# A two-layer graph network on one core: the last edge stage over edges ordered by destination tile, without accumulating scatters

### What is the reference?

```python
h = relu(layernorm(x))                                     # layer 0
res = x_child[dst] - (relu(h[src] @ W1 + b1) @ W2 + b2)    # indices past 6249 take the last child
agg = segment_sum(res, src, N) / max(count(src), 1)
x = x + layernorm(h + agg @ Wu + bu) * gamma + beta
h = relu(layernorm(x))                                     # layer 1
msg = l2_normalize(concat([h[src], edge_attr], axis=1))    # 192 numbers an edge
agg = segment_sum(msg, dst, N) / max(count(dst), 1)
x = x + l2_normalize(agg @ W.T + b)
```

### What was edited?

A new stage "order" after the first edge stage sorts the edges into 392 buckets of 128 destination nodes: counts of each tile by one-hot matmuls, running sums over tiles, and, per unit, a transposed one-hot, an equality matrix of the tile by matmul, a mask of earlier edges and the row number (`rec_rows`). It also draws up the plan of 784 steps, each a pair of one tile of ordered edges and one bucket of nodes.

In "up", GpSimd scatters each edge's record (64 attributes, `src`, `dst`) to its place in the new table `rec`, with four indirect DMAs a unit that don't accumulate; two of GpSimd's elementwise operations go to VectorE (the gamma product joins the subtraction, x1 is one more operation of four parts), the squares go to ScalarE, and the zeros for `sum1` go.

In l1, records are loaded in order, `node_msg` is gathered by `src`, lengths are summed on ScalarE, and messages are 194 wide (128 projected, one length, 64 attributes, a one for the count). Each of the 784 steps is one comparison on VectorE (`hots`), one fp32 matmul, and one VectorE addition of the result from PSUM to the bucket's sums in a ring; finished units are stored with plain DMAs. The edge projection and the division by the count move to "out", which reads 194-wide rows and gets four transposes, four matmuls and a ScalarE copy a unit.

```diff
+RW = EC + 2
+MW = TW + EC + 1
+RAW = TW + RW
+HI, LO = -(-NP // (2 * UNIT)), 2 * G
+STEPS = 2 * TILES
+TURN = 16
+HALF = TURN // 2
+AHEAD = 4
+RING = 16
+KCOLS = 7
+assert STEPS % TURN == 0 and P * KCOLS >= STEPS + AHEAD and 2 * UNIT * HI == NP
...
-        sum0, sum1, x1 = table("sum0", ROWS, D), table("sum1", ROWS, D), table("x1", NP, D)
+        sum0, sum1, x1 = table("sum0", ROWS, D), table("sum1", NP, MW), table("x1", NP, D)
+        rec = table("rec", NP, RW)
+        starts, turn_rows = table("starts", HI, LO, I32), table("turn_rows", P, KCOLS + 1)
...
+            @block.vector
+            def _(dve):
+                dve.wait_ge(dst_in, 16)
+                nc.vector.tensor_scalar(half_i[:, :], dst_q[:, :], 10, None,
+                                        ALU.logical_shift_right).then_inc(key_step, 1)
+                nc.vector.tensor_scalar(lo_i[:, :], dst_q[:, :], 7, G, ALU.logical_shift_right,
+                                        ALU.bitwise_and).then_inc(key_step, 1)
+                dve.wait_ge(key_step, 1)
+                nc.vector.tensor_copy(hi_b[:, :], half_i[:, :]).then_inc(key_step, 1)
+                dve.wait_ge(key_step, 3)
+                nc.vector.tensor_scalar(half_i[:, :], dst_q[:, :], G - 1, None,
+                                        ALU.bitwise_and).then_inc(key_step, 1)
+                dve.wait_ge(key_step, 4)
+                nc.vector.tensor_tensor(lo_b[:, :], lo_i[:, :], half_i[:, :], ALU.add).then_inc(key_step, 1)
+                dve.wait_ge(consts, 1)
+                dve.wait_ge(key_step, 5)
+                for c in range(7):
+                    t = slice(c * HOT, (c + 1) * HOT)
+                    nc.vector.tensor_tensor(
+                        hot_lo[:, t, :], iota_lo[:, :].unsqueeze(1).broadcast_to([P, HOT, LO]),
+                        lo_b[:, t].unsqueeze(2).broadcast_to([P, HOT, LO]), ALU.is_equal)
+                    nc.vector.tensor_tensor(
+                        hot_hi[:, t, :], iota_hi[:, :].unsqueeze(1).broadcast_to([P, HOT, HI]),
+                        hi_b[:, t].unsqueeze(2).broadcast_to([P, HOT, HI]), ALU.is_equal).then_inc(hi_hot, 1)
...
+                nc.vector.tensor_tensor_scan(
+                    first[:, 1:LO * TILES + 1], no_counts[:, :].broadcast_to([HI, LO * TILES]),
+                    counts[:, :, :].rearrange("h l t -> h (l t)"), 0.0, ALU.add, ALU.add).then_inc(summed, 1)
+                dve.wait_ge(offset_ready, 1)
+                nc.vector.tensor_copy(offset[:, :], ps_cnt[0:HI, 0:1]).then_inc(row_step, 1)
+                dve.wait_ge(summed, 1)
+                dve.wait_ge(row_step, 1)
+                nc.vector.tensor_scalar(first_i[:, :, :].rearrange("h l t -> h (l t)"), first[:, 0:LO * TILES],
+                                        offset[:, 0:1], None, ALU.add).then_inc(placed, 1)
...
+                for c in range(UNITS // OU):
+                    dve.wait_ge(ranked, (c + 1) * OU)
+                    nc.vector.tensor_tensor(
+                        spots[:, c % 2, :, :, :],
+                        spot_banks[c % 2][:, 0:OU * G * 2 * LO].rearrange("p (t a l) -> p t a l", a=2, l=LO),
+                        hot_lo[:, c * OU * G:(c + 1) * OU * G, :].unsqueeze(2).broadcast_to([P, OU * G, 2, LO]),
+                        ALU.mult).then_inc(spot_used, 1)
+                    dve.wait_ge(spot_used, c + 1)
+                    nc.vector.reduce_sum(row_f[:, c * OU * G:(c + 1) * OU * G], spots[:, c % 2, :, :, :].rearrange(
+                        "p t a l -> p t (a l)"), mybir.AxisListType.X).then_inc(row_step, 1)
...
+            @block.tensor
+            def _(pe):
+                for t in range(TILES):
+                    if t % HOT == 0:
+                        pe.wait_ge(hi_hot, t // HOT + 1)
+                    ins = nc.tensor.matmul(count_banks[t // BT][0:HI, t % BT * LO:(t % BT + 1) * LO],
+                                           hot_hi[:, t, :], hot_lo[:, t, :], start=True, stop=True)
+                    if t % BT == BT - 1 or t == TILES - 1:
+                        ins.then_inc(counted, 1)
...
+                def turn(u):
+                    if u > 1:
+                        pe.wait_ge(turned_out, u - 1)
+                    for k in range(G):
+                        ins = nc.tensor.transpose(
+                            turn_banks[u % 2][:, :].bitcast(BF16)[0:HI, k * P:(k + 1) * P],
+                            hot_hi[:, u * G + k, :], ident_b[:, :])
+                    ins.then_inc(turned, 1)
+
+                def same(u):
+                    if u > 1:
+                        pe.wait_ge(masked, u - 1)
+                    bank = same_banks[u % 2]
+                    nc.tensor.matmul(bank[:, :], ident_b[:, :], flat(later[:, :, :]), start=True, stop=False)
+                    pe.wait_ge(turned_out, u + 1)
+                    for k in range(G):
+                        of = hi_t[:, u % 4, k * P:(k + 1) * P]
+                        ins = nc.tensor.matmul(bank[:, k * P:(k + 1) * P], of, of, start=False, stop=(k == G - 1))
+                    ins.then_inc(same_ready, 1)
+
+                def rank(u):
+                    if u % OU == 0 and u >= 2 * OU:
+                        pe.wait_ge(spot_used, u // OU - 1)
+                    if u == 0:
+                        pe.wait_ge(placed, 2)
+                    pe.wait_ge(masked, u + 1)
+                    for k in range(G):
+                        t = u * G + k
+                        at = spot_banks[u // OU % 2][:, (t % (OU * G)) * 2 * LO:(t % (OU * G) + 1) * 2 * LO]
+                        nc.tensor.matmul(at, hi_t[:, u % 4, k * P:(k + 1) * P],
+                                         first_b[:, :, :, t].rearrange("h a l -> h (a l)"), start=True, stop=False,
+                                         skip_group_check=True)
+                        ins = nc.tensor.matmul(at[:, 0:LO], mask[:, u % 2, k * P:(k + 1) * P], hot_lo[:, t, :],
+                                               start=False, stop=True, skip_group_check=True)
+                    ins.then_inc(ranked, 1)
+
+                for u in range(UNITS + 2):
+                    if u < UNITS:
+                        turn(u)
+                    if 0 <= u - 1 < UNITS:
+                        same(u - 1)
+                    if 0 <= u - 2:
+                        rank(u - 2)
+
+            @block.scalar
+            def _(act):
+                for c, bank in enumerate(count_banks):
+                    n = min(BT, TILES - c * BT)
+                    act.wait_ge(counted, c + 1)
+                    nc.scalar.copy(counts[:, :, c * BT:c * BT + n], bank[0:HI, 0:n * LO].rearrange(
+                        "h (t l) -> h l t", l=LO)).then_inc(count_out, 1)
+                for u in range(UNITS + 1):
+                    if u < UNITS:
+                        if u > 3:
+                            act.wait_ge(ranked, u - 3)
+                        act.wait_ge(turned, u + 1)
+                        nc.scalar.copy(hi_t[:, u % 4, :], turn_banks[u % 2][:, :].bitcast(BF16)[0:HI, 0:UNIT]
+                                       ).then_inc(turned_out, 1)
+                    if u >= 1:
+                        if u > 2:
+                            act.wait_ge(ranked, u - 2)
+                        act.wait_ge(same_ready, u)
+                        nc.scalar.activation(mask[:, (u - 1) % 2, :], same_banks[(u - 1) % 2][:, :],
+                                             ACT.Relu).then_inc(masked, 1)
...
-                    if u := at.ahead(SCALE):
-                        if due(u.r - 1):
-                            pool.wait_ge(n2_ready, u.r - 1)
-                        pool.wait_ge(h1t_ready, u.r + 1)
-                        nc.gpsimd.tensor_tensor(sq_s[:, u.c2, :], h1t_s[:, u.c2, :],
-                                                h1t_s[:, u.c2, :], ALU.mult).then_inc(sq_ready, 1)
-                    if u := at.ahead(X1):
-                        pool.wait_ge(z_ready, u.r + 1)
-                        nc.gpsimd.tensor_tensor(y_s[:, u.c, :], y_s[:, u.c, :], gamma_g[:, :],
-                                                ALU.mult).then_inc(zg_ready, 1)
...
-                    if u := at.ahead(X1):
-                        if not u.stays and due(u.n):
-                            pool.wait_ge(x1_out[u.d], u.n * 16)
-                            pool.wait_ge(h1_ready, u.r - 7)
-                        pool.wait_ge(xb_ready, u.r + 1)
-                        pool.wait_ge(zg_ready, u.r + 1)
+                    if u := at.ahead(1):
+                        if due(u.n4):
+                            pool.wait_ge(rec_out[u.c4], u.n4 * (16 * G))
+                        nc.gpsimd.tensor_copy(put[:, u.c4, :], rec_rows[:, bass.ds(u.r * G, G)]
+                                              ).then_inc(put_ready, 1)
+                    if u := at.ahead(0):
+                        pool.wait_ge(put_ready, u.r + 1)
+                        pool.wait_ge(edge_in[u.c4], u.n4 * 16 + 16)
```

(193 more changed lines are left out.)

487 lines of the change are left out of this document (313 added, 174 removed).

### What does the profiler show before the change?

The page is one execution under the profiler, slowest core; times in us unless marked ns, Lnnn a source line. Parts: engine busy times, 40 slices in busy tenths (PEclk is TensorE's granted clock), DMA queues, the critical chain, the costliest instruction groups (busy, mean ns, idle before and its releaser), DMA issues. The chain is left out here.

```text
span 2841.7 us, 47840 instructions
## 1 busy us (share of the span) xinstructions
PE 1703.7 (60%) x9933; PEld 1305.3 (46%) x9933; DVE 1809.0 (64%) x8774; ACT 936.9 (33%) x3100; POOL 1924.6 (68%) x1584
## 2 busy tenths in 40 slices
PE   5534344359999999998656565555556565653000
PEld 2223233226777777777545444444444454542000
DVE  5645555449988888896645455454545454453999
ACT  1000000017888888887111111111111111110887
POOL 0188888846666666665788888888888888885222
PEclk8656656669999999999666776766666666665555
DMA  7743434333555554554444444444444444433998
GB/s 269 273 75 68 73 68 70 72 77 117 162 165 167 166 159 164 165 176 157 101 72 72 71 72 71 75 69 75 69 73 72 71 72 71 72 64 49 300 300 280
DMA packets 238898, 342.04 MB, mean 120 GB/s; under 512 B 34806, under 2 KB 115452, under 8 KB 236988
## 3 DMA queue, kind: packets, MB, share of 16 engines
q1 hardware_dynamic: 139644, 239.04, 27.3%
q0 software_dynamic: 96832, 75.64, 19.1%
q10 hardware_dynamic: 2304, 26.22, 2.2%
HBM read 184.24 MB, written 156.51 MB: 120 GB/s over the span
## 5 line engine op out<-in xcount | busy, mean ns | idle before, releaser
L365 POOL DMA_INDIRECT sum<-l_combined,l_put x536 | 862.0, 1608 | 171.0 <-issue 158.9
L293 PE MATMUL ps_cnt<-l_onehot_t,l_onehot_p 128*128 128x392 f16 x392 | 178.2, 502 | 503.2 <-DVE l_onehot_t L248 500.6
L354 POOL DMA_INDIRECT l_taken<-node_msg,l_take x392 | 383.2, 978 | 129.3 <-issue 117.3
L346 ACT COPY l_combined<-ps_sum 128x512 f32<-128x512 f32 x134 | 78.5, 586 | 1117.1 <-DMA sum<-l_combined,l_put 742.1
L335 PE MATMUL ps_sum<-l_msg,l_marks 128*128 128x128 f32 x1960 | 377.7, 377 | 8.1 <-issue 4.3
L335 PEld LDWEIGHTS ps_sum<-l_msg,l_marks 128*128 128x128 f32 x1960 | 374.0, 293 | 17.9 <-issue 12.7
L293 PEld LDWEIGHTS ps_cnt<-l_onehot_t,l_onehot_p 128*128 128x128 f16 x392 | 40.6, 104 | 609.8 <-DVE l_onehot_t L248 609.6
L335 PE MATMUL ps_sum<-l_taken,l_marks 128*128 128x128 bf16 x1080 | 119.1, 308 | 275.7 <-DMA l_taken<-child_proj,l_take 275.7
L354 POOL DMA_INDIRECT l_taken<-child_proj,l_take x148 | 155.3, 1050 | 162.5 <-DVE l_take L691 117.7
L335 PEld LDWEIGHTS ps_sum<-l_taken,l_marks 128*128 128x128 bf16 x1080 | 110.8, 145 | 292.4 <-issue 245.4
L316 DVE CUSTOM_DVE_ANT_0 l_junk<-l_marks,before 128x256 bf16<-128x256 f32 (+7 forms) x540 | 233.9, 489 | 4.7
(11 more groups left out here) (181 smaller groups left out, 4328.3 us busy)
## 6 DMA issues: line engine op xcount, KB each, us to landing
node_msg<-up_msg_s SPq DMA_DIRECT2D x98, 258.0 KB, 2.6
sum<-zeros_big ACTq DMA_DIRECT2D x14, 1792.0 KB, 8.8
up_x_s<-in_x SPq DMA_DIRECT2D x98, 256.0 KB, 2.9
up_s_s<-sum SPq DMA_DIRECT2D x98, 256.0 KB, 2.9
sum<-zeros SPq DMA_DIRECT2D x98, 256.0 KB, 3.1
l_keys<-in_dst_rows SPq DMA_DIRECT2D x98, 256.0 KB, 3.4
out_s_s<-sum SPq DMA_DIRECT2D x98, 256.0 KB, 4.0
out<-out_res_s SPq DMA_DIRECT2D x98, 256.0 KB, 3.8
```

The lines of the kernel that those rows point to most:

```text
L293: nc.tensor.matmul(cnt_bank[:, 0:TILES], onehot_p[:, u.c2 * G + t, :], onehot_t[:, u.c2 * G + t, :], start=False, stop=False, skip_group_c ...
L354: nc.gpsimd.indirect_dma_start(rows[:, u.c, k, :], None, source[:, :], bass.IndirectOffsetOnAxis(ap=take[:, u.c, k:k + 1], axis=0)).then_i ...
L365: nc.gpsimd.indirect_dma_start(target[:, :], bass.IndirectOffsetOnAxis(ap=put[:, u.c, k:k + 1], axis=0), combined[:, u.c2, k * D:(k + 1) * ...
```

### How fast was the old version?

| | us |
|---|---|
| median of 3 runs (2850.11 to 2853.98) | 2852.17 |
| span of the profiled execution | 2841.7 |
| busy: PE / DVE / ACT / POOL | 1703.7 / 1809.0 / 936.9 / 1924.6 |
| DMA: moved, mean rate | 342.04 MB, 120 GB/s |

### What was expected?

The last edge stage was taken as bound by GpSimd's indirect DMAs. From 2852 us, less 485 there, plus 265 ordering, 40 node stage and 45 output stage, came 2717 us, with less zeroing 2710 us, range 2570 to 2840.

### Faster or slower?

Change in run time: +6.2%.

| | us |
|---|---|
| before, median of 4 runs (2849.51 to 2853.98) | 2851.14 |
| after, median of 4 runs (3026.35 to 3029.45) | 3028.41 |
| ratio after to before, 95% interval | 1.0625, 1.061 to 1.064 |
| span of the profiled execution after | 3024.6 |

The kernel got slower by 177 us, where a gain of about 140 us had been forecast. The stages follow one another, so the loss can be read stage by stage. First the kernel before, busy time by stretch, cut at the first instruction of each stage: up to the end of the first edge stage, node stage, last edge stage, output stage (columns: stretch, its length, busy us of each engine, granted TensorE clock, DMA share, GB/s).

What follows compares the result with a forecast made beforehand.

Steps and rivals of the forecast that it cites:

- The last edge stage is bound by GpSimd's indirect DMAs: Last edge stage: scatters take 7.7 us of each 12.7 us unit; without them about 1245 us becomes 760, 485 less.
- the 490 steps that were counted on: Last edge stage, second half of the tiles: some 490 of 784 steps go at the steps' pace, about 440 us.
- the 0.8 forecast: Last edge stage, VectorE: comparison 0.40 us plus addition about 0.40 make 0.8 us a step, about 0.9 with register loads.
- The ordering stage takes 265 us: New ordering stage, standing alone: 98 units with two ScalarE evictions and 1.9 us of TensorE each, plus counting and running sums.
- The node stage gets 40 us longer: Node stage: VectorE and ScalarE have little room and get about 0.5 and 0.8 us a unit, GpSimd four scatters.
- The output stage gets 45 us longer: Output stage: DMA engines are at 0.87 and rows grow by half, so about 45 us more.
- The strongest way to the other side: VectorE-TensorE waits make steps 1.2 us (940 us for 784), ordering takes 350 us: about 2975 us; chance of slower 0.11.

### Why was the prediction wrong?

The main cause of the slowdown: the ordering of the edges is a stage of its own, with nothing beside it, and takes 295.6 us. With its loop over units left out the kernel took 2796.3 us, less than the 2848.9 us of the kernel before; with it, it takes 3028.4 us. It decides the sign only because two more stages got slower, by 122.8 and 151.0 us: the gain of 382.6 us in the last edge stage covers about two thirds of the 569 us.

The forecast was 2710 us, 318 us too low, and it had most of the ordering in it. What it missed is, stage by stage, 106 us in the output stage, 102 us of the gain in the last edge stage, 83 us in the node stage and 31 us in the ordering.

- *The last edge stage is bound by GpSimd's indirect DMAs, at 12.7 us a unit, and without the accumulating scatters it falls by 485 us.* The direction was right: the stage took 1272.8 us before and 890.2 after. The gain was over-stated by 102 us: the stage had been put at 1245 us before and 760 us after. A step was put at 0.9 us and took 1.06, which for the 490 steps that were counted on makes about 78 us; the rest was not separated. The mis-sized term is the pause between groups of steps, of which the register loads were put at 0.1 us a step: the comparison and the addition overlap and take 0.65 us, less than the 0.8 forecast, but 18 loads stand ahead of every eight steps and VectorE does nothing meanwhile, 0.4 us a step with all that the pause holds. With 16 of them left out a step took 0.83 us, and the stage 753.8 us.
- *The ordering stage takes 265 us.* It takes 295.6. The kind was right (nothing overlaps it, TensorE paces it); the term that was too small is TensorE's work on a unit, for which 1.9 us had been put without a working, and which took 2.5 us (244 us for 98) at a granted clock of 0.50. This was 31 us of the error.
- *The node stage gets 40 us longer, by 0.5 us more work a unit on VectorE and 0.8 us on ScalarE.* It got 122.8 us longer. The added work was counted about right (0.46 us of busy time on VectorE, as shown below, and 0.71 us on ScalarE); what had been put at nothing is that VectorE and GpSimd hold each other up. The x1 operation, now on VectorE, and GpSimd's remaining addition of beta run at the same time: the addition took 1.92 us instead of 1.27, and a 128x4 operation of VectorE with two tiles from SBUF, the on-chip memory, took 1087 ns instead of 149, ending when the addition ended. With the addition cut to four columns that operation took 154 ns and the stage 796.3 us. VectorE's busy time in the stage was 627.70 us before, 753.63 us after, and 672.55 us with the addition cut: 126 us more for a stage 122.8 us longer, of which 45 us, 0.46 us a unit, stay without the collision. The four scatters a unit were not to blame: with a plain store in their place the stage still took 845.9 us. How the remaining 64 us divide was not separated by a run; 40 us of them had been forecast.
  The Trainium skill, page "SBUF — State Buffer", section "Who interferes with whom", says that a VectorE instruction with two SBUF inputs contends with a GpSimd instruction that reads SBUF, and that the ports they share are an exclusive lock. The trace agrees, with 1087 ns beside the addition against 154 ns without it.
- *The output stage gets 45 us longer, by its larger transfers.* It got 151.0 us longer, and this step failed in kind: the DMA share went down from 0.87 to 0.67. The forecast looked at bytes and put the order of the new work at nothing: transposes, a ScalarE copy and a multiplication had been put into one round, VectorE's result waited for a root queued behind the copy, and the next transposes waited for the counts queued behind that result, 3.66 us a unit. The same work with counts, transposes and copy one unit earlier, and the copy at the end of ScalarE's round, took 298.3 us instead of 371.6 and the kernel 2953.3 us. So 73 us of the 151 were the order; the other 78 us, TensorE's new work and the larger rows together, were not separated, and the 45 us may be in them. Moving only the multiplication one unit later made the kernel slower, 3121.8 us, since it closed another round.
- *The strongest way to the other side: steps of 1.2 us and 350 us of ordering.* The direction came true, and of this path a part: steps of 1.06 us and 295.6 us. Those two alone would have ended at about 2843 us, just below the kernel before; the node and output stages, which it left out, made up 189 of the 318 us.

What the prediction got right was the gain's source and its order of size. What it lacked was a look at the schedule of the stages into which the work moved.

### What carries over to other kernels?

A new stage that nothing overlaps has to be set in full against the gain of the stage that it serves; here 215 us of ranking stood alone on TensorE while GpSimd and the DMA queues were all but idle. Work that is moved to another stage is to be placed in that stage's order as well: for each new link ask whether an engine now waits for work of the same round, and run the link one unit ahead if so, with all that goes before it (here 73 us). In loops that take addresses from tables, count the register loads and their place: 16 loads ahead of every eight steps cost 136 us here, with nothing busy in the profile.

### What did the runs show of the hardware that was not expected?

- A register load on VectorE cost about 0.1 us (16 fewer for eight steps gave 0.23 us a step, and shortened the shortest recurring pause between groups from 2.75 to 1.25 us), and the profile counts none of it as busy: it appears only as idle time before the next comparison.
- TensorE's granted clock stayed at 0.50, the lower of its two levels (1.2 GHz), all through the ordering loop, although the profile has it busy 242.03 of 244 us; it was 0.51 in the output stage with its transposes and copies moved ahead, with TensorE busy 263.80 of 298.30 us. In the node stage it was 0.89 (after) and 0.96 (before), with TensorE busy 766.56 of 855.5 and 710.57 of 732.7 us.
- GpSimd's and VectorE's elementwise operations lengthened each other (1.27 to 1.92 us, 149 to 1087 ns), while four indirect DMAs of GpSimd a unit, 0.99 us each, cost the same stage 10 us in all (855.5 us with them, 845.9 us with a plain store).
